# Loading x in 32 transfers of 256 KB, three under way, in place of 16 of 512 KB, two under way

### What does this kernel compute?

```python
def layer(inputs, w, qw1, qw2, kw1, kw2, qdd, kdd):
    x = inputs.reshape(b, G, h // G, t, s)          # G = 1
    wI = w + jnp.eye(w.shape[-1], dtype=w.dtype)
    ret = jnp.einsum('BGMTS,GMN->BGNTS', x, wI)
    hq = jnp.einsum('BGMTS,BTGIM->BGITS', x, qw1)
    ret = ret + jnp.einsum('BGITS,BTGIM->BGMTS', hq, qw2)
    hk = jnp.einsum('BGMTS,BSGIM->BGITS', x, kw1)
    ret = ret + jnp.einsum('BGITS,BSGIM->BGMTS', hk, kw2)
    ret = ret + x * qdd.transpose(0, 2, 3, 1)[:, :, :, :, None]
    ret = ret + x * kdd.transpose(0, 2, 3, 1)[:, :, :, None, :]
    return ret.reshape(b, h, t, s)
x = layer(x, layer 0's parameters); x = layer(x, layer 1's parameters)
```

### Which lines change?

Each chunk's transfer is cut into two of 4 rows (one group of PAIR rows), 2 KB in place of 4 KB in each of 128 partitions, each with a semaphore of its own. A transfer waits until the third one before it has landed, where a chunk waited for the second one before it. TensorE waits for both halves of a chunk ahead of its fill. The layout of x in DRAM is changed to fit. SyncE's other loads keep their places between the chunks.

```diff
+HALVES = 2
+HALF_PAIRS = CHUNK2 // HALVES
...
-IN_FLIGHT = 2
+IN_FLIGHT = 3
...
-        x_loaded = [sem(f"x_loaded{j}") for j in range(CHUNKS)]
+        x_loaded = [sem(f"x_loaded{j}_{h}") for j in range(CHUNKS) for h in range(HALVES)]
...
                 def load_x(j):
-                    if j >= IN_FLIGHT:
-                        sp.wait_ge(x_loaded[j - IN_FLIGHT], DMA)
-                    sp.dma_start(X[:, CHUNK2 * j:CHUNK2 * (j + 1)].rearrange("q a s c -> q (a s c)"), x[j]
-                                 ).then_inc(x_loaded[j], DMA)
+                    for half in range(HALVES * j, HALVES * (j + 1)):
+                        if half >= IN_FLIGHT:
+                            sp.wait_ge(x_loaded[half - IN_FLIGHT], DMA)
+                        sp.dma_start(X[:, HALF_PAIRS * half:HALF_PAIRS * (half + 1)].rearrange("q a s c -> q (a s c)"),
+                                     x[half]).then_inc(x_loaded[half], DMA)
...
                 for n in range(FILLS):
-                    pe.wait_ge(x_loaded[n], DMA)
+                    for half in range(HALVES * n, HALVES * (n + 1)):
+                        pe.wait_ge(x_loaded[half], DMA)
...
-    xs = _np.asarray(inputs['x']).reshape(CH, CORES, CHUNKS, CHUNK2, PAIR, GROUPS, COLS
-                                          ).transpose(1, 2, 5, 0, 3, 6, 4).reshape(CORES, CHUNKS, P, FLAT)
+    xs = _np.asarray(inputs['x']).reshape(CH, CORES, CHUNKS * HALVES, HALF_PAIRS, PAIR, GROUPS, COLS
+                                          ).transpose(1, 2, 5, 0, 3, 6, 4).reshape(CORES, CHUNKS * HALVES, P, FLAT // HALVES)
```

### What did one profiled run look like?

One profiled execution on the slowest core, in us unless ns is written; L12 is line 12 of the kernel. 1 busy time (PEld: TensorE's weight loads), 2 busy tenths in 40 slices (PEclk: granted clock), 3 DMA queues, 4 the chain that ended last, 5 costly groups with the idle time before them and its releaser, 6 DMA issues.

```text
span 131.4 us, 6876 instructions; the slowest of 8 cores (128.1 to 131.4 us)
## 1 busy us (share of the span) xinstructions
PE 109.2 (83%) x3276; PEld 97.6 (74%) x3276; DVE 75.4 (57%) x92; ACT 53.3 (41%) x70; POOL 20.3 (15%) x18
## 2 busy tenths in 40 slices
PE   5995986959787959998999599958999799789660
PEld 2444986949776949987999488947899699788660
DVE  4609070306489479189869837692077366547360
ACT  3109533394729836733777169436900000000000
POOL 2029200490086077000000000000000000000000
PEclk9999999995999999999999999999999999999996
DMA  3989987788677700000000000000037646656465
GB/s 87 142 296 181 264 265 192 248 236 210 211 257 177 198 6 5 5 7 5 0 7 5 5 0 5 5 0 5 5 142 312 272 185 267 278 214 263 177 256 223
DMA packets 5371, 18.45 MB, mean 140 GB/s; under 512 B 608, under 2 KB 736, under 8 KB 5344
## 3 DMA queue, kind: packets, MB, share of 16 engines
q1 hardware_dynamic: 5120, 17.62, 42.4%
q10 hardware_dynamic: 224, 0.41, 0.9%
HBM read 9.63 MB, written 8.39 MB: 137 GB/s over the span
## 4 chain that ended last, share of the span: by engine, by line
PE 76%; issue 11%; DVE 10%; POOL 0%; POOLq 0%
PE PS L486 48%; PE PS L500 16%; PE PS L543 6%; DVE W L376 5%; PE PS L535 3%; PE PS L522 3%; DVE Y L406 3%; DVE X L406 1%; DVE C L373 1%; POOL ident L237 0%; POOL ident L235 0%; POOLq L237 0%; POOLq L591 0%
## 5 line engine op out<-in xcount | busy, mean ns | idle before, releaser
L486 PE MATMUL PS<-X,W 64*64 64x64 f32 x1024 | 33.9, 292 | 8.3 <-issue 6.8
L486 PEld LDWEIGHTS PS<-X,W 64*64 64x64 f32 x1024 | 31.1, 153 | 10.9 <-issue 10.7
L486 PE MATMUL PS<-Y,W 64*64 64x64 f32 x1024 | 31.4, 292 | 3.3 <-issue 3.3
L486 PEld LDWEIGHTS PS<-Y,W 64*64 64x64 f32 x1024 | 29.7, 150 | 4.8 <-issue 4.6
L406 DVE TENSOR_TENSOR X<-PS,X 128x1024 f32<-128x1024 f32 x16 | 19.6, 1225 | 19.3 <-PE PS L486 13.5
L406 DVE TENSOR_TENSOR Y<-PS,Y 128x1024 f32<-128x1024 f32 x16 | 19.3, 1221 | 9.1 <-PE PS L500 6.1
L307 ACT ACTIVATE Y<-PS 128x1024 f32<-128x1024 f32 x16 | 16.4, 1022 | 17.9 <-PE PS L486 17.8
L310 ACT ACTIVATE X<-PS 128x1024 f32<-128x1024 f32 x16 | 16.2, 1028 | 15.2 <-PE PS L500 15.2
L500 PE MATMUL PS<-Y,W 64*64 64x128 f32 x512 | 19.0, 271 | 3.5 <-DVE Y L406 2.9
L500 PE MATMUL PS<-X,W 64*64 64x128 f32 x512 | 19.6, 271 | 1.3 <-DVE Y L406 0.7
L376 DVE TENSOR_SCALAR W<-PS,mask 128x512 f32<-128x512 f32 (+1 forms) x24 | 14.1, 655 | 11.1 <-PE PS L522 11.1
(11 more groups left out here) (24 smaller groups left out, 30.9 us busy)
## 6 DMA issues: line engine op xcount, KB each, us to landing
X<-in_x_dram SPq DMA_DIRECT2D x16, 512.0 KB, 5.2
out_dram<-X SPq DMA_DIRECT2D x16, 512.0 KB, 3.2
RF<-in_row_factors_dram SPq DMA_DIRECT2D x1, 288.0 KB, 5.9
F<-in_col_factors_dram ACTq DMA_DIRECT2D x1, 256.0 KB, 7.6
F<-in_col_factors_dram SPq DMA_DIRECT2D x1, 256.0 KB, 6.6
RF<-in_row_factors_dram SPq DMA_DIRECT2D x1, 144.0 KB, 3.0
RF<-in_row_factors_dram ACTq DMA_DIRECT2D x1, 144.0 KB, 3.5
KD<-in_col_diag_dram SPq DMA_DIRECT2D x1, 128.0 KB, 8.1
```

Source lines behind the costliest of these rows:

```text
L486: last = nc.tensor.matmul(banks[HALF * j:HALF * (j + 1), i, a, :, c], weights[at, (NEAR * n + v) % BATCH], moving, start=True, stop=True)
```

### How fast was the old version?

| | |
|---|---|
| time, median of 2 runs | 133.79 us (133.27 to 134.31) |
| the profiled execution's own time | 133.18 us |
| its span (slowest core) | 131.4 us |
| spans of the 8 cores | 128.1 to 131.4 us |
| TensorE matmuls busy | 109.2 us (83%) |
| VectorE busy | 75.4 us (57%) |
| ScalarE busy | 53.3 us (41%) |
| GpSimd busy | 20.3 us (15%) |
| DMA, mean over the span | 140 GB/s, 18.45 MB |

### What did the forecast say?

TensorE was taken to bound the first stage, stopped by late instruction blocks (6.8 us of pauses) and not by x. 133.8 us minus 0.3 us gave 133.5 us, range 131.7 to 136.3 us.

### Faster or slower?

New time over old: 1.0107, so slower.

The changed kernel takes 135.86 us (median of 23 runs, 133.96 to 136.67) against 134.1 us before (median of 22 runs). The ratio is 1.0107, 95% interval 1.0072 to 1.0142, slower by about 1.4 us; it is taken without the executions in which the cores of one die ran longer, which the medians still hold, and so it is lower than the ratio of the two medians.

A forecast was written before the change was run, and what follows sets the result against it.

The forecast's parts named there:

- the case held likeliest: Whole kernel: time within 2% of the kernel before, chance 0.70.
- TensorE does not wait for x in this stage, and earlier landings buy nothing: First stage, sixteen fills from x: x lands 2 to 7 us ahead, so earlier landings gain nothing.
- Two pieces still under way at each landing are 512 KB, as before, so the load rate should stay: Load of x: 512 KB remain under way at each landing, as before, so the rate stays unchanged.
- Packets of half the size may let instruction blocks through sooner or later, 0 to 1.5 us either way, most likely 0.3 us gained: TensorE's 6.8 us of pauses in the fills: smaller packets shift them 0 to 1.5 us, likely 0.3 us gained.
- The rival named for a slower time: Load of x: 768 KB under way cuts the rate some 11%, adding 2 to 4 us, 137 us; slower by over 2%: 0.18.

### Why was the prediction wrong?

**The main cause.** The change cut the bytes under way from 1 MB to 768 KB, and x came too slowly for TensorE. Against the kernel before it measured a ratio of 1.0107 (1.0072 to 1.0142). The DMA rate between 14 and 44 us fell from 222 to 197 GB/s (means of eight cores), the last piece landed at 52.8 in place of 46.3 us, and TensorE's pauses that end at a landing of x grew from 0.2 to 2.8 us per core. With the same 256 KB transfers and four under way, 1 MB again, the last piece landed at 45.3 us and the kernel took 0.9998 of the time before (0.9949 to 1.0048); with two under way it took 1.0834.

**The time: 133.5 us was predicted, most likely 0.3 us faster; it got slower by a ratio of 1.0107, about 1.4 us.** The measured 135.86 us lies within the range given (131.7 to 136.3 us), and the change is within 2%, the case held likeliest. The direction was wrong.

**"TensorE does not wait for x in this stage, and earlier landings buy nothing": right on the whole, read from too few cores and chunks.** With three 512 KB transfers under way x was there 6.7 us earlier and the ratio was 1.001 (0.9971 to 1.0049). But the lead was read at two chunks of the slowest core, 2 to 3 us at chunk 5 and about 7 us at chunk 13, where the trace has 3.2 and 5.7 us from the landing to the start of the fill; the 7 us were counted to a matmul in the middle of the fill. On the same core chunk 4 had only 1.4 us. On core 0 of the same execution four of the sixteen fills began within 0.1 us of their landing, and 1.6 us went in waits for x. The margin was thinner than the two chunks showed.

**"Two pieces still under way at each landing are 512 KB, as before, so the load rate should stay": this is the step that failed.** It counted what is left when one transfer lands and took the DMA engines to be kept busy by that. It left out that a landing does not come sooner in step with the bytes: from 0.5 to 1.5 MB under way, three times the bytes, the time from issue to the last engine's landing grew only 1.8 times, so the fewer the bytes, the lower the rate. The medians on the profiles' pages, each of the slowest core, are:

| transfers under way | bytes under way | issue to landing, median | bytes over that time | last landing after the first issue, mean of 8 cores |
|---|---|---|---|---|
| 2 x 256 KB | 0.5 MB | 3.8 us | 138 GB/s | 61.3 us |
| 3 x 256 KB (the change) | 0.75 MB | 4.6 us | 171 GB/s | 51.4 us |
| 4 x 256 KB | 1 MB | 5.2 us | 202 GB/s | 43.9 us |
| 2 x 512 KB (before) | 1 MB | 5.2 us | 202 GB/s | 45.0 us |
| 3 x 512 KB | 1.5 MB | 6.9 us | 228 GB/s | 38.3 us |

The time goes by the bytes under way, not by the size of one transfer: both kinds with 1 MB take 5.2 us on these cores. The means of all eight cores' medians are lower and in the same order: 3.5, 4.4, 4.9, 5.2 and 6.4 us. An estimate from the column is 2.2 us plus 3.1 us for each MB under way, which gives 3.8, 4.5, 5.3 and 6.9 us. The 8.39 MB of x at the rates of the fourth column would take 61, 49, 42 and 37 us, and the last column follows that order. The DMA engines' busy share between 14 and 44 us fell from 0.81 to 0.76 (means of eight cores): with four 256 KB transfers it was 0.87, so the engines had room for more and were short of requests.

The Trainium skill, "DMA: Bandwidth & Descriptors", section "Anatomy of one DMA — SWDGE (gpsimd) path", gives about 2.0 us fixed plus bytes / 436e9 for a transfer issued from GpSimd, and puts most of the fixed part on the confirmation of the last write. The estimate of 2.2 us for windows of transfers from SyncE is near that fixed part; what makes it up here, no run shows. The moving part is slower here: the estimate of 3.1 us per MB is 338 GB/s, with eight cores loading at once.

**"Packets of half the size may let instruction blocks through sooner or later, 0 to 1.5 us either way, most likely 0.3 us gained": not seen.** Transfers of 512 KB read as 2 KB pieces took 0.9972 of the time before (0.9926 to 1.0019). A packet of 4 KB of x took 244 ns before, in the mean of the eight cores, and one of 2 KB took 121 ns in that kernel, so twice as many packets took no more engine time. Instruction packets of 16,384 bytes took 1.2 us in that kernel between 14 and 44 us, as before (means of eight cores). In the changed kernel they did take 1.5 us, but there TensorE's pauses away from landings of x became shorter in all, so they are not the loss.

**The rival named for a slower time was the true mechanism, with its price too high.** This rival had 768 KB under way in place of 1 MB and put the rate 11% lower, because a piece might still take 4.4 us to land. It took 4.4 us in the mean of the eight cores' medians (4.6 us on the slowest core), and the rate fell by 11%. The rival then added 2 to 4 us, for 137 us. Two readings of the traces give the 1.4 us. The kernel had a lead to use up first: the last piece of x landed 6.4 us later, but 5.1 us had lain between its landing and the last fill, and 0.1 us lay there after the change, on every core. That leaves 1.4 us. Seen along the whole stage, the waits for x replaced other waits: the pauses of TensorE that do not end at a landing fell from 7.7 to 6.3 us per core while those that do rose by 2.6 us. These 1.2 us net, and 0.2 us between the pauses, are the 1.3 us by which the stage grew, as far as single profiles can tell: with three 512 KB transfers under way the stage was 0.9 us longer in its profile although the time was unchanged. With two 256 KB transfers under way this exchange was complete, 18.5 us against 0.4 us. A time slower by over 2% was given a chance of 0.18, and it did not come; the mechanism deserved more weight in the forecast itself, as nothing in the profile said that the landing time (5.2 us with 1 MB under way) would fall in step with the bytes.

### What carries over to other kernels?

When a load is cut into smaller pieces, keep the product of size and number under way: divide it by the issue-to-landing time on the page to get the rate, and expect that time to have a fixed part (here, by the estimate, about 2.2 us of 5.2 us) that smaller pieces don't remove. Compare the resulting last landing with the consumer's need chunk by chunk, on all cores and not only on the slowest. A wait that appears where another, unrelated one already stood costs only what it outlasts, so price it by the length of the stage and not by the sum of the pauses.

### What did the runs show of the hardware?

TensorE's other pauses sit at fixed places of its instruction stream, not of its data. In the kernel before, 49 of the 54 of them on the eight cores end at the same seven matmuls of the x stage, those that follow its 182nd, 309th, 403rd, 522nd, 617th, 744th and 838th, on six to eight cores each, although x lands at other times on each core. In the same kernel the trace has one packet of 16,384 bytes on the instruction queue for about every 128 pairs of weight load and matmul, and on core 6 in the x stage such packets end at 16.68, 21.70, 26.87, 32.39, 36.75, 41.66 and 47.08 us. TensorE resumes at 18.05, 23.05, 28.44, 33.74, 38.01, 42.93 and 48.39 us, in each case 1.3 to 1.6 us later. Over the eight cores 49 of the 54 pauses end 1.2 to 1.7 us after such a packet. The pauses come to 7.7 us of a stage of 41.8 us. That late blocks cause them was read from this pattern and not tried by an experiment. Nor does the packet's own length set the pause: it took 1.1 us in the median (0.9 to 1.9 us) between 14 and 44 us, where the pauses behind such packets come to 6.9 us per core, and 1.1 us (0.9 to 1.4 us) between 60 and 85 us, where as many packets have 1.1 us of pauses behind them. What makes the difference is open.

The Trainium skill, "Runtime: NRT & Kernel Launch", section "Instruction fetch mechanics", states blocks of 16 KiB, 256 instructions, fetched ahead by the sequencer's own queue, at a cost that is mostly hidden. The size agrees with the 16,384 bytes here. If the reading above is right, the cost was not hidden in the x stage, where every one of the seven packets above stands ahead of a pause of 0.38 to 1.58 us.

The 16 engines of one transfer do not land together. For transfers of x issued after the first 12 us, the median time (mean of eight cores) from issue to the first engine's landing and to the last one's was:

| transfers under way | first engine | last engine | between the two |
|---|---|---|---|
| 2 x 512 KB (before) | 3.6 us | 5.0 us | 1.4 us |
| 3 x 256 KB (the change) | 2.7 us | 4.4 us | 1.6 us |
| 4 x 256 KB | 3.3 us | 4.9 us | 1.7 us |

The change brought the first landing forward by 0.9 us and the last by only 0.6 us. Most of both came from the fewer bytes under way: pieces of half the size alone, with 1 MB under way as before, gave 0.3 and 0.1 us.
